# Attention and gated MLP of a layer in one block, the MLP's first group inside the attention's last step

**Trace summary.** The page is one execution under the profiler, slowest core; times in us unless marked ns, Lnnn a source line. Parts: engine busy times, 40 slices in busy tenths (PEclk is TensorE's granted clock), DMA queues, the critical chain, the costliest instruction groups (busy, mean ns, idle before and its releaser), DMA issues. The chain is left out here.

```text
span 1814.5 us, 34723 instructions; the slowest of 8 cores (1803.3 to 1814.5 us)
## 1 busy us (share of the span) xinstructions
PE 1494.2 (82%) x12526; PEld 1115.8 (61%) x12526; DVE 1269.1 (70%) x3191; ACT 1003.7 (55%) x2447; POOL 479.1 (26%) x649
## 2 busy tenths in 40 slices
PE   4698885769999799699997986799999966876767
PEld 2366774347787699577876885444444434765657
DVE  3774997569998565599885665388888815853854
ACT  3312430658878554488885442247777743852663
POOL 1262852054453000454540002100000014402310
PEclk9798896889999899899998997869999987988898
DMA  4000100021000100210001002412222102011000
GB/s 106 24 24 18 33 5 1 1 61 35 21 13 6 34 19 1 61 30 25 13 6 29 25 24 82 149 49 72 61 62 71 40 1 82 4 52 61 20 8 15
DMA packets 42858, 65.38 MB, mean 36 GB/s; under 512 B 8426, under 2 KB 26496, under 8 KB 41024
## 3 DMA queue, kind: packets, MB, share of 16 engines
q1 hardware_dynamic: 41472, 62.04, 11.8%
q0 software_dynamic: 288, 0.79, 0.2%
q10 hardware_dynamic: 928, 0.34, 0.1%
HBM read 51.78 MB, written 8.52 MB: 33 GB/s over the span
## 5 line engine op out<-in xcount | busy, mean ns | idle before, releaser
L2243 DVE TENSOR_REDUCE ah_mpart<-ah_ps_m 128x1 f32<-128x1024 f32 x192 | 228.2, 1217 | 54.0 <-PE ah_ps_m L2283 53.9
L2204 ACT ACTIVATE ah_pm<-ah_ps_s 128x512 f32<-128x512 f32 x384 | 204.6, 597 | 60.4 <-PE ah_ps_s L2301 56.0
L1329 POOL TENSOR_TENSOR wa_turned<-wa_by_cos,wa_by_sin 128x1024 f32<-128x1024 f32 x43 | 102.2, 2377 | 281.7 <-DVE wa_by_sin L1444 281.7
L2283 PE MATMUL ah_ps_m<-ah_k_st,ah_q_st 48*128 48x512 f32 x384 | 154.6, 482 | 26.0 <-DVE ah_mpart L2243 14.8
L1380 ACT ACTIVATE wa_pr<-wa_pr,wa_nmx 128x256 f32<-128x256 f32 x336 | 167.0, 509 | 7.8 <-DVE wa_nmx L1492 6.2
L2301 PEld LDWEIGHTS ah_ps_s<-ah_q_st,ah_k_st 50*128 50x128 f32 x512 | 82.7, 191 | 95.4 <-ACT ah_pm L2204 77.0
L2301 PE MATMUL ah_ps_s<-ah_q_st,ah_k_st 50*128 50x512 f32 (+1 forms) x512 | 137.6, 380 | 3.3 <-DMA ah_q_st<-ah_m2T 1.1
L1321 POOL TENSOR_TENSOR wa_rn<-wa_ssm,consts 128x16 f32<-128x16 f32 x43 | 126.7, 2946 | 3.6
L1398 ACT ACTIVATE wa_pT<-wa_ps_p 128x512 f32<-128x512 f32 x168 | 92.2, 597 | 61.0 <-PE wa_ps_p L1600 61.0
L1486 DVE CUSTOM_DVE_ANT_0 wa_pr<-wa_ps_s,wa_mask 128x256 f32<-128x256 f32 x336 | 121.8, 419 | 4.1 <-PE wa_ps_s L1651 3.8
L1600 PE MATMUL wa_ps_p<-identity,wa_pr 128*128 128x128 f32 x672 | 102.8, 288 | 23.0 <-ACT wa_pr L1389 17.4
(11 more groups left out here) (294 smaller groups left out, 4427.1 us busy)
## 6 DMA issues: line engine op xcount, KB each, us to landing
lw_stage<-in_l_w_dram SPq DMA_DIRECT2D x36, 256.0 KB, 3.5
ah_k_st<-k_parts SPq DMA_DIRECT2D x32, 256.0 KB
lw_stage<-in_l_wqkv_dram SPq DMA_DIRECT2D x24, 256.0 KB, 3.1
wa_table_in<-in_l_table_all_dram SPq DMA_DIRECT2D x32, 128.0 KB
k_parts<-ai_parts SPq DMA_DIRECT2D x16, 256.0 KB
ah_k_st<-k_parts SPq DMA_DIRECT2D x32, 128.0 KB
ah_q_st<-q_parts SPq DMA_DIRECT2D x32, 96.0 KB
late<-inner SPq DMA_DIRECT2D x42, 63.5 KB
```

The costliest lines, as they stand in the source:

```text
L1329: nc.gpsimd.tensor_tensor(turned[:, :, :], by_cos[:, :, :], by_sin[:, :, :], ALU.add).then_inc(sum_done, 1)
L2204: nc.scalar.activation(pm[:, i % RING * COLS:(i % RING + 1) * COLS], ps_s[i % 3][:, :], ACT.Exp, scale=DF ** -0.5).then_inc(p_ready, 1)
L2243: nc.vector.reduce_max(mpart[:, u, i // 2, i % 2:i % 2 + 1], ps_m[i % 2][:, :, :].rearrange("p a k -> p (a k)"), AX_X).then_inc(max_done, 1)
L2283: mm = nc.tensor.matmul(ps_m[i // 2 % 2][:, i % 2, :], q_st[MAX_ROWS, u, t * P:(t + 1) * P].bitcast(F32R), k_st[MAX_ROWS, u, ch * COLS:(ch ...
```

**Timings so far.**

- time, median of 3 runs: 1830.98 us (1821.72 to 1831.82)
- profiled execution, time: 1816.31 us
- profiled execution, span of the slowest core: 1814.5 us (cores 1803.3 to 1814.5)
- PE busy: 1494.2 us (82%)
- DVE busy: 1269.1 us (70%)
- ACT busy: 1003.7 us (55%)
- POOL busy: 479.1 us (26%)
- granted TensorE clock, mean of each core: 0.898 to 0.912 of full speed

**Task.**

```python
def _layer(x, wqkv, qs, ksc, wo, lg, lb, w1, b1, w2, b2):
    h = shift_token(x)                     # upper half of the channels comes from the token before
    q, k, v = jnp.split(h @ wqkv, 3, axis=-1)
    ...
    q = l2norm(q) * qs                     # 8 heads of 64
    k = l2norm(k) * ksc
    q, k = rotary_xpos(q, k)
    o = local_attention(q, k, v)           # window of 128, own and previous window
    x = x + o @ wo
    h = shift_token(x)
    ...                                    # layer norm of h
    h = h @ w1 + b1
    a, g = jnp.split(h, 2, axis=-1)        # 682 wide each
    h = a * jax.nn.gelu(g, approximate=False)
    x = x + h @ w2 + b2
    return x
```

**Modification.** Both functions now build their tiles and stages and hand back their programs for the engines; `local_transformer` puts them into one block without a barrier between. Of the attention's last step, the parts "p" and "o" are emitted by the MLP: "p" after the MLP's steps 0 and 1 (normalise and turn the first group), "o" between the two halves of that group's hidden products. The MLP's buffers lie where the attention's front had its own, with waits until those are free; in the second transformer some lie in other dead memory. The first group is turned in `ps_a`'s banks. The loads of the next attention's weights are cut one step later. For two groups (`short`, the second transformer) the MLP's stages have another order: `outwards` of a group right after its hidden products, and `turn` of the second group behind it.

```diff
+                    @block.vector
+                    def _(dve):
+                        attention.vector(dve, "main")
+                        mlp.vector(dve, range(2))
+                        mlp.vector(dve, range(2, END), lambda: attention.vector(dve, "o"))
+
+                    @block.scalar
+                    def _(act):
+                        attention.scalar(act, "main")
+                        mlp.scalar(act, range(2))
+                        attention.scalar(act, "p")
+                        mlp.scalar(act, range(2, END), lambda: attention.scalar(act, "o"))
+
+                    @block.tensor
+                    def _(pe):
+                        attention.tensor(pe, "main")
+                        mlp.tensor(pe, range(2))
+                        attention.tensor(pe, "p")
+                        mlp.tensor(pe, range(2, END), lambda: attention.tensor(pe, "o"))
...
+    tiles = lambda stages, each_step=None: pipeline(nt, 4, [attended(*each) for each in stages], each_step, range(nt + L_LATE - 1))
...
-        S.close()
+        elif part == "p":
+            turn_p(2, 3)(*LAST)
+        elif part == "o":
+            weigh(2, 3)(*LAST)
+            times_wo(*LAST)
...
+    ps_g, ps_a, ps_t, ps_o = ps("g", 2), ps("a", 2), ps("t", KD), ps("o", half)
+    turns = lambda n: ps_t if n else ps_a
+    short = ng == 2
...
-                pipeline(ng, 2, [(1, normalise), (2, gate(0, MT // 2)), (1, cut_z), (0, stats),
-                                 (2, gate(MT // 2, MT)), (3, residual)] + ([(4, add_half)] if finish else []),
-                         lambda n: load.low(dve, n - 1))(dve)
+        if short:
+            order = [first_half, attention_rest, second_half, (1, stats), (1, normalise), (1, cut_z), (2, residual)] + later(2, halves_added)
+        else:
+            order = [(1, normalise), first_half, attention_rest, (1, cut_z), (0, stats), second_half, (3, residual)] + later(4, halves_added)
+        pipeline(ng, 2, order, lambda n: load.low(dve, n - 2), steps)(dve)
...
-                pipeline(ng, 2, [(2, gelus(0, MT // 2)), (1, turned), (2, gelus(MT // 2, MT))],
-                         lambda n: load.high(act, n - 1))(act)
+        order = [second_half, (1, turned)] if short else [(1, turned), second_half]
+        pipeline(ng, 2, [first_half, attention_rest] + order, high, steps)(act)
...
-                pipeline(ng, 2, [(2, hidden(0, MT // 2)), (1, turn), (3, outwards), (2, hidden(MT // 2, MT))])(pe)
+        order = [second_half, (2, outwards), (1, turn)] if short else [(1, turn), (3, outwards), second_half]
+        pipeline(ng, 2, [first_half, attention_rest] + order, None, steps)(pe)
```

More of the change, by code:

```diff
@@ L23 @@
 from contextlib import ExitStack
+from dataclasses import dataclass
 import numpy as np
@@ L58, in ds, with pipeline @@
     return bass.ds(start, size)
-def pipeline(units, unroll, stages, each_step=None):
+def pipeline(units, unroll, stages, each_step=None, steps=None):
     def program(eng):
         last_lag = max(lag for lag, _ in stages)
-        for n in range(units + last_lag):
+        for n in steps if steps is not None else range(units + last_lag):
             for lag, stage in stages:
@@ L105, in __call__, with of @@
         return s
+    def of(self, part):
+        return lambda name: self(f"{part}_{name}")
     def close(self):
@@ L1036, in local_transformer @@
                 norm = LateNorm(nc, sb, S, inner, late, shifted, consts, skip, groups)
[L1037 to L1040, removed]
-                S.close()
+                c_front, c_banks = ExitStack(), ExitStack()
@@ new lines, in local_transformer @@
+                cols, gelu_table = sb("mlp_cols", [P, 2 * KD + 2 * MT]), sb("gelu_table", [P, 1])
+                cols_in = S("cols_in")
+                attention, attended = window_attention(nc, c_layer, c_front, c_banks, S, inner, ident, consts, w, W, layer, masks[layer],
+                                                       first, nt - first, skip - first, late, shifted, groups, norm)
+                c_front.close()
+                c_banks.close()
+                mlp, END = gated_mlp(nc, c_layer, S, attended, inner, ident, consts, w, W, layer, 1 if layer == 0 else 0 if again else None,
+                                skip, groups, late, norm, (x, store, stored, not again) if layer == 1 else None, spare,
+                                     cols, cols_in, gelu_table)
@@ new lines, in local_transformer, with _ @@
+                with nc.Block() as block:
+                    @block.sync
+                    def _(sp):
+                        sp.dma_start(cols[:, :], w["mlp_cols"][layer]).then_inc(cols_in, 16)
+                        attention.sync(sp)
+                        mlp.sync(sp)
+                    @block.gpsimd
+                    def _(pool):
+                        attention.gpsimd(pool)
+                        mlp.gpsimd(pool)
+                    @block.vector
[15 more added lines that the diff above has]
+                        mlp.tensor(pe, range(2, END), lambda: attention.tensor(pe, "o"))
@@ new lines, in local_transformer, with wait_weights, wait_wo, wait_inner @@
+                S.close()
+@dataclass
+class Engines:
+    sync: object
+    gpsimd: object
+    scalar: object
+    vector: object
+    tensor: object
+@dataclass
+class Attended:
+    load: object
+    front_free: object
+    wo: tuple
+    inner: tuple
+    scores: tuple
+    p: tuple
+    def wait_weights(self, eng):
+        eng.wait_ge(self.load.low_ready, len(self.load.pieces))
+    def wait_wo(self, eng):
+        eng.wait_ge(*self.wo)
+    def wait_inner(self, eng):
+        eng.wait_ge(*self.inner)
+    def wait_scores(self, eng):
+        eng.wait_ge(*self.scores)
@@ new lines, in window_attention @@
+    sb = lambda name, shape, dt=F32: c.enter_context(nc.sbuf_tensor(tag + name, shape, dt))
+    sb_front = lambda name, shape, dt=F32: c_front.enter_context(nc.sbuf_tensor(tag + name, shape, dt))
+    mask = sb("mask", [P, 3, 2 * P])
+    exp_table = sb("exp_table", [P, 1])
+    ss = sb("ss", [P, 2, 2 * HL])
+    ssm = sb("ssm", [P, 2, 2 * HL])
+    rn = sb("rn", [P, 2, 2 * HL])
+    v = sb("v", [P, 4, IN])
+    qT = [sb(f"qT_{part}", [P, 4, P], F32R) for part in ("high", "low")]
+    kT = [sb(f"kT_{part}", [P, 4, 3, P], F32R) for part in ("high", "low")]
@@ new lines, in window_attention @@
+    mx = sb("mx", [P, 2, HL])
+    nmx = sb("nmx", [P, 2, HL])
+    sums = sb("sums", [P, 2, HL])
+    rsum = sb("rsum", [P, 2, HL])
+    pr = sb("pr", [P, HL, 2 * P])
+    pT = sb("pT", [P, 2, 4, P])
+    oT = [sb(f"oT_{part}", [P, 4, P], F32R) for part in ("high", "low")]
+    table_in = sb_front("table_in", [P, 3, TABLE])
+    table = sb_front("table", [P, 3, TABLE])
+    scales = sb_front("scales", [P, TABLE])
+    hT = [sb_front(f"hT_{part}", [P, 4, KD, P + 4], F32R) for part in ("high", "low")]
@@ new lines, in window_attention @@
+    S = S.of("wa")
+    table_arrived = [S(f"table_in{i}") for i in range(3)]
+    loaded, cleared, table_ready = S("loaded"), S("cleared"), S("table_ready")
+    h_turned, hT_high, hT_low = S("h_turned"), S("hT_high"), S("hT_low")
+    q_done, k_done, v_done, v_ready = S("q_done"), S("k_done"), S("v_done"), S("v_ready")
+    q_squared, k_squared, ss_done, ss_max, rn_ready = (
+        S("q_squared"), S("k_squared"), S("ss_done"), S("ss_max"), S("rn_ready"))
+    q_rotated, k_rotated, sum_done, qk_ready = S("q_rotated"), S("k_rotated"), S("sum_done"), S("qk_ready")
@@ new lines, in window_attention, with sync, load_table, shift @@
+    LAST = nt - 1, (nt - 1) % 4
+    tiles = lambda stages, each_step=None: pipeline(nt, 4, [attended(*each) for each in stages], each_step, range(nt + L_LATE - 1))
+    ahead = lambda stage: lambda step: stage(0, 0) if step == nt + L_ATT - 1 else None
+    def sync(sp):
+        def load_table(n):
+            if n >= 3:
+                sp.wait_ge(table_ready, n - 2)
+            sp.dma_start(table_in[:, n % 3, :], w["table"][:, first + n, :, :].rearrange("p c d -> p (c d)")).then_inc(
+                table_arrived[n % 3], 16)
+        for dst, src in ((scales[:, :], w["scales"][layer].rearrange("o c d -> o (c d)").to_broadcast([P, TABLE])),
+                         (mask[:, :, :], masks)):
+            sp.dma_start(dst, src).then_inc(loaded, 16)
+        for n in range(min(3, nt)):
+            load_table(n)
+        rows_of = inner[:, :].rearrange("p (s d) -> p s d", d=D)
+        to = late[:, :].rearrange("p (s d) -> p s d", d=P)
+        def shift(n):
+            sp.wait_ge(inner_done, n - skip + 1)
+            slot, arrived = first + n + 1, shifted[groups.of_tile[n - skip]]
+            sp.dma_start(to[1:P, n - skip, :], rows_of[0:P - 1, slot, P:D]).then_inc(arrived, 16)
+            sp.dma_start(to[0:1, n - skip, :], rows_of[P - 1:P, slot - 1, P:D]).then_inc(arrived, 16)
+        for n in range(nt + L_LATE + 1):
+            if n < nt:
+                load.issue(sp, n)
+            if n + 3 < nt:
```

(198 more changed lines are left out.)

828 lines of the change are left out of this document (319 added, 509 removed).

**After the run.** The kernel needs nearly the same time, 0.49% more.

The changed kernel is slower: 1840.11 us (median of 20 runs) against 1827.22 us for the kernel before in the same series (20 runs); the ratio is 1.0049 (95% interval 1.0027 to 1.0071), that is 5 to 13 us, with 9 us in the middle. The forecast was 1829 us, with the two effects in balance.

What follows compares the result with a forecast made beforehand. The prediction took TensorE to wait on chains of short steps at four attention-to-MLP borders. Some 5 us gained in the first transformer and some 5 us lost in the second sum to about zero: 1829 us, range 1814 to 1839 us.

Steps and rivals of the forecast that it cites:

- the two effects: First transformer: some 2.5 us gained per border, 5 us for two; second transformer: some 5 us lost for both; sum about zero.
- the sum: Gains and losses at the four borders between attention and MLP, added up: about zero.
- a long MLP gains some 2.5 us: First transformer, eight groups: each border gains some 2.5 us, from a 6.8 us earlier start less 4.3 us given back.
- the earlier start: First group of an MLP: its first hidden product starts about 6.8 us earlier, its normalisation no longer waiting for the attention's end.
- the attention's rest: From the start of the weighing to the residual, now between the first group's two halves: 4.3 us given back.
- the short order's two bare waits: Second transformer, each MLP: two latencies made bare by the new order, 3.25 us and 3.3 us, 6.5 us together.
- the first group's last gate: Second transformer: group one's outward product now follows its own last gate directly, a bare wait of 3.25 us.
- the second group's way to its first product: Second transformer: the second group's turn stands behind group one's outward product, leaving 3.3 us bare before its first hidden product.
- a clock kept up at the border: Second transformer's borders between attention and MLP: a clock kept up may save about 1.5 us of each MLP's loss.

**Why the prediction was wrong.**

The main cause of the outcome, against the forecast, lies in the second transformer: the weights of the next attention are loaded too late, and from the MLP's last residual to the next layer it takes 8.0 us where it took 2.8 us. The forecast had nothing for these 5.2 us. Besides, the new order of the two short MLPs (those of the second transformer, with two groups) costs more than their earlier start gains, 4.3 and 2.1 us in the profile; the medians of the old code themselves differ there by up to 2.1 us between profiles. The two long MLPs (those of the first transformer, with eight groups) gain 4.4 us, and the end of the program 0.9 us. Together these stretches are 6.3 us longer. The MLPs alone came out near the forecast, which had a gain of 5 us in the long ones and a loss of 5 us in the short ones; what it lacked is the 5.2 us between the layers.

The timed runs bear this out in part. With the change in the second transformer alone the kernel is slower by 0.59% (interval 0.33 to 0.84%), with it in the first alone the ratio is 1.0006 (0.9981 to 1.0031), and with the weight load alone put ahead of the last residual in the changed kernel 1.0009 (0.9987 to 1.0031).

1. **The step that failed: the sum ended at the MLP's last residual.** The forecast added up what PE gains and loses inside each MLP, and let the later load of the next attention's weights pass without a price, though the diff shows it (`n - 1` became `n - 2`); no reason was given for putting it at nothing. In the second transformer this load has three steps for a pipeline of two groups. One step later, together with a residual that the short order puts one step earlier, its second third now comes behind the last residual, and the last third needs the stage that the second third frees. So a DMA, two casts and two subtractions are on the path where nothing else is left to run. With the load moved ahead of the residual the 8.0 us became 2.5 us; with only the load made late in the kernel before, its 2.8 us became 8.3 us. The timeline shows the chain after the residual: a first low part frees the stage by 1645.0 us, from the DMA's issue at 1645.02 to ScalarE's start at 1647.66 us it is 2.6 us, and the last low part ends 2.1 us after that, at 1649.75 us; only then can the barrier pass. The Trainium skill, page "DMA: Bandwidth & Descriptors", section "Rules for kernel authors", says to issue a DMA early and to wait for it late, so that its fixed setup cost overlaps; this trace agrees: with the load moved, the same DMA was issued 12 us ahead of the last residual (1641.58 against 1653.64 us), and the 2.5 us behind the residual hold none of it.

2. **Right: a long MLP gains some 2.5 us.** The forecast took the earlier start, 6.8 us, less the attention's rest, 4.3 us, that now stands between the halves of the first group. Measured on core 0 were 6.1 us and 4.3 us, and the two long MLPs took 2.1 and 2.3 us less. The start lost 0.5 us of its gain to the clearing of a buffer by GpSimd, which comes after the normalisation factor and for which VectorE waited (604.52 to 605.01 us).

3. **Right in kind, with both terms too large: the short order's two bare waits.** The forecast was 3.25 us for the first group's last gate and 3.3 us for the second group's way to its first product, 6.5 us together. Measured on core 0 were 2.0 and 2.8 us. The 3.25 us, read from the end of the kernel before, held a residual (0.70 us at 1799.53 us) that the new place does not have, and were for three tiles; at the end of the changed kernel the same wait for three tiles, without that residual, is 2.4 us (1794.51 to 1796.94 us), and the first group has two tiles. The 3.3 us held the turn itself (1.12 us), which TensorE does in either order; the wait behind it was 2.2 us for two tiles and is 2.8 us for three. With the order alone in the kernel before, the short MLPs took 3.9 and 5.8 us more; with the joined block as well 1.7 and 3.5 us more. The forecast had some 2.5 us for each. That this came out near is in part luck: the waits were put 1.7 us too high, and the joined block gave back 2.2 and 2.3 us where the forecast counted 4.0 us (2.5 us for the earlier start and 1.5 us for the clock).

4. **A term without a row: a clock kept up at the border would save 1.5 us.** The sum took this off each short MLP, and no run shows it as a whole. In the last MLP on core 0 the first group's products do run at the upper of TensorE's two levels (2.4 GHz; granted clock 0.99 from 1758.54 to 1763.00 us): the first 18 took 2.4 us, where they took 3.75 us before, 1.3 us less. But PE now waits 2.0 and 2.8 us in the middle of this MLP, and the lower level (1.2 GHz) comes back behind the second wait: the 24 products of 384 columns from 1781.02 us took 6.0 us, and the 24 from 1787.06 us on 4.2 us, so 1.8 us are lost there. The kernel before had its own such loss behind the wait at its end, where the last 54 products took 8.14 us, against 6.75 us now. Over the whole of the last MLP the granted clock of the median core was 0.90 before; after, it was 0.91 to 0.94 on five cores, 0.85 on one and 0.71 on two. What is left of the gain was not separated from the rest.

What stays open: the stretches sum to 6.3 us and the timed runs say 9 (5 to 13) us, and whether the rest is anything but scatter is not settled. What the late load costs of the whole time is not settled by the timed runs: with the load moved ahead in the changed kernel the ratio falls from 1.0049 to 1.0009, some 7 us, but with the load alone made late in the kernel before it is 1.0012 (0.9986 to 1.0039), which is not clear of nothing. The 5.2 us are shown by the stretches. Nor is it shown by a timed run that the first transformer's 4 us arrive in the whole: with the change there alone they are seen in the trace of both its MLPs, but the interval of the ratio ends at a gain of 3.5 us (0.19% of 1821.5 us).

**What to carry to other kernels.**

When a pipeline's order is changed, price what hangs on its last steps too, above all loads for the next stage: one step more of lag was free here in a pipeline of eight groups (the gap behind it grew by 0.2 us), and was bare in one of two (5.2 us). A stage that is put into another's waits takes its own waits along; count the time from its first to its last instruction as given back, not only its busy time. And where single executions scatter by more than the effect, compare stretches between fixed instructions on every core, rather than spans.

**What the hardware showed unexpectedly.**

In the profiled execution of the changed kernel cores 4 and 5 took 61.3 to 62.2 us for each of the short MLPs, where cores 0 and 1 took 54.4 to 54.5 us. The stretch table (busy time of each engine with its number of instructions, the granted clock, DMA share, GB/s) has core 5 in a run of products without a wait:

```profile
1611.16:1615.30 4.14, 4.14 (x32) 3.96 (x30) 1.64 (x4) 1.25 (x3) 0.00 (x0) 0.81 0.15 30
```

and core 0 in the same run of the other short MLP:

```profile
1767.09:1770.85 3.76, 3.76 (x32) 3.55 (x30) 1.59 (x4) 1.25 (x3) 0.00 (x0) 1.00 0.04 11
```

The granted clock is 0.81 there, which is neither of the two levels, and PE is busy throughout in both. None of the other profiled executions has a share of this kind in its short MLPs, so it is not put down to the change. It is one reason why the median of the first short MLP after the change (58.0 us, and 57.4 us without cores 4 and 5) lies above 55.4 us, with the change in the second transformer alone, and 57.0 us, with the weight load moved. At other times the share of 0.81 shows in four of the other profiled executions too, the one of the kernel before included, and wherever it shows it is on both cores of a pair (0 and 1, 2 and 3, 4 and 5 or 6 and 7), at nearly the same times: in this execution on cores 2 and 3 in parts of the time from 282 to 444 us, on cores 6 and 7 from 29 to 461 us, and on cores 4 and 5 from 1554 us on. The Trainium skill, page "TensorE: Matmul & The Clock Gate", section "Seeing it yourself", names a peak-current limiter that takes a whole die to 13/16 of the clock. The 0.81 agrees with that figure; the reach does not, since cores 6 and 7 of the same die had only the two levels in their short MLPs. Whether it is this limiter, and what set it off, no run here shows.
